# A decoder block with a selective scan: scan units of four state indices by 32 channels, four column tiles of 32 in the sums, step sizes loaded from memory

## The chip, the cores and the metric

The kernel runs on one core of one Trainium2 chip. The metric is the time of one execution on the device in microseconds, the median of several.

## The reference

For 16 sequences of 256 tokens of width 512, a block of three parts, each followed by a layer norm: a selective scan (Mamba-like), a WKV mix, and a feed-forward layer with 8-bit weights. Everything is float32. The change acts in the scan:

```python
E, N = 1024, 16
delta = softplus(x @ wd1.T @ wd2.T + wd2_b)      # step sizes, [B, L, E]
A = -exp(A_log)                                   # [E, N]
Bm, Cm = x @ wB.T, x @ wC.T                       # [B, L, N]
def step(h, inp):                                 # over the 256 tokens
    d_l, b_l, c_l, x_l = inp
    h = exp(d_l[:, :, None] * A) * h + (d_l * x_l)[:, :, None] * b_l[:, None, :]
    y_l = einsum('ben,bn->be', h, c_l)            # sum over the 16 state indices
    return h, y_l
y = (ys + x * W_D) * silu(skip)
```

## The kernel before

Each sequence is one batch of the program, and a batch has 64 slots and 32 scan units, one per two slots. A unit is a tile of 128 partitions by 4 groups by 256 tokens. Its partitions are two state indices times 64 channels, so `delta` and `dx` (step size times x) are copied from their own tiles to both halves of the partitions, and B and C rows are broadcast to 64 partitions each. For a unit ScalarE writes the decays with exp into `ah_ps`, GpSimd writes `u = dx * B`, VectorE scans along the tokens and multiplies by C into `hc`, and TensorE adds the two state indices and, by accumulating eight units, all sixteen, in `y_ps`. The other matmuls (the jobs: projections, norms and feed-forward of neighbouring batches, with 8-block pieces of weights in a ring of six) are spread evenly over the slots, and each engine's program walks the slots in order. TensorE does a slot's share of jobs and then the unit's sum; all DMA is issued in order by one queue engine.

Of the kernel before, what the change touches and what calls it, by code (L numbers as in the profile page):

```python
# [14 lines left out]
QN, QC = 4, 2  # L15
M2, G = N // 2, 2 * QC
UNITS, SLOTS = QN * M2, QN * N
DEEP = 3
FAR, SLOWEST = 1e28, -1e-25
H = P // 2  # L20
EPS = 1e-5
# [122 lines left out]
SOFT = END["dl", 3] + 3  # L144
DX_POOL, DELTA_SP, DX_SP = (SOFT + 5, 2, 18, 34), (SOFT + 2, 0, 15, 31), (SOFT + 4, 1, 17, 33)
SQ_ACT, X_DVE = 6, 6
# [6 lines left out]
LEAVE = 1  # L153
LOAD_BC = (-12, -8, -4, 0)
LOAD_XA, LOAD_XS, STORE = -2 * SLOTS + 10, 32, END["var3", 0] + 7
# [4 lines left out]
def build(nc, w, out):  # L160
    with ExitStack() as ctx:
        def sb(name, shape, dt=FP32):
            return ctx.enter_context(nc.sbuf_tensor(name, shape, dt))
# [4 lines left out]
        def sem(name):  # L168
            return ctx.enter_context(nc.semaphore(name))

        bc_d = nc.dram_tensor("bc_d", [B, N, 2, L], FP32, kind="Internal").ap()
        ffn_d = nc.dram_tensor("ffn_d", [P, F_ALL, P], FP32, kind="Internal").ap()

# [7 lines left out]
        w_d = sb("w_d", [P, EC])  # L181
        neg_a = sb("neg_a", [P, QN * G, M2])
        pick = sb("pick", [P, H])
# [22 lines left out]
        bc = sb("bc", [2 * N, L])  # L206
        bcs = sb("bcs", [P, M2, 2, L])
        e_sb = sb("e_sb", [P, EC, L])
# [31 lines left out]
                 "rms_read half_r refined rn conv "  # L240
                 "in_read silu_x sk_read silu_g d1_read bc_read far delta dx delta_in dx_in "
                 "a u scan hc nsum skip_zero skip_id skip_ready yg r bc_stored x1 x2 x3 stored "
# [7 lines left out]
        rst = {n: sem("s_rstd_" + n) for n in ("var", "var2", "var3")}  # L250
        s_bc = [sem(f"s_bc_in{g}") for g in range(4)]
        s_ring = [sem(f"s_ring{r}") for r in range(RING)]
# [37 lines left out]
        def _(sp):  # L290
# [22 lines left out]

            def delta_halves(b, q):

                sp.wait_ge(s["delta"], at(b, QN, q))
                if b * QN + q > 0:
                    sp.wait_ge(s["delta_in"], 64 * (b * QN + q))
                if b * QN + q >= 2:
                    sp.wait_ge(s["a"], at(b * QN + q - 2, M2, M2 - 1))  # L320
                for to in range(2):
                    for part in range(2):
                        sp.dma_start(delta[to * H:(to + 1) * H, q % 2, part::2, 1:],
                                     half(e_sb, q)[part * H:(part + 1) * H, :, 1:]).then_inc(s["delta_in"], 16)

            def dx_halves(b, q):

                sp.wait_ge(s["dx"], at(b, QN, q))
                if b * QN + q >= 2:
                    sp.wait_ge(s["u"], at(b * QN + q - 2, M2, M2 - 1))  # L330
                for to in range(2):
                    for part in range(2):
                        sp.dma_start(dx[to * H:(to + 1) * H, q % 2, part::2],
                                     v_sb[part * H:(part + 1) * H]).then_inc(s["dx_in"], 16)

# [4 lines left out]

            def load_bc(b, g):
                if g == 0:
                    sp.wait_ge(s["bc_stored"], at(b, 32, 31))
                if b > 0:
                    sp.wait_ge(s["u"], at(b - 1, UNITS, 3 * M2 + 2 * g + 1))
                    sp.wait_ge(s["hc"], at(b - 1, UNITS, 3 * M2 + 2 * g + 1))
                for t in range(2):
                    sp.dma_start(bcs[t * H:(t + 1) * H, 2 * g:2 * g + 2],
                                 bc_d[b, M2 * t + 2 * g:M2 * t + 2 * g + 2].partition_broadcast(H)
                                 ).then_inc(s_bc[g], 16)  # L350

# [20 lines left out]
            for i in range(FIRST, LAST):  # L372
                for k in range(SLOTS):
                    for q in range(QN):
                        b = batch_at(i, k, DELTA_SP[q])
                        if b is not None:
                            delta_halves(b, q)
                        b = batch_at(i, k, DX_SP[q])
                        if b is not None:
                            dx_halves(b, q)  # L380
                    b = batch_at(i, k, END["proj", 0] + BY_DVE)
                    if b is not None:
                        store_bc(b)
                    for g in range(4):
                        b = batch_at(i, k, LOAD_BC[g])
                        if b is not None:
                            load_bc(b, g)
                    for r in DONE_IN.get((i, k), ()):
# [27 lines left out]
        def _(act):  # L416
# [7 lines left out]
            def exp_half(b, k):  # L424
                q, m = divmod(k // 2, M2)
                if k % 2 == 0:
                    if m == 0:
                        act.wait_ge(s["delta_in"], at(b, 64 * QN, 64 * q + 63))
                    if at(b, UNITS, k // 2 - 2) > 0:
                        act.wait_ge(s["hc"], at(b, UNITS, k // 2 - 2))  # L430
                for g in (0, 1) if k % 2 == 0 else (2, 3):
                    ins = nc.scalar.activation(ah_ps[k // 2 % 2][:, g], delta[:, q % 2, g], ACT.Exp,  # L432
                                               scale=neg_a[:, G * q + g, m:m + 1])
                if k % 2:
                    ins.then_inc(s["a"], 1)

            def softplus(b, q):
                act.wait_ge(full["dl"], at(b, QN, q))
                if b > 0 and q == 0:
                    act.wait_ge(s["delta_in"], at(b, 64 * QN, -1))  # L440
                    act.wait_ge(s["dx"], at(b, QN, -1))
                for c in range(QC):
                    ch = QC * q + c
                    ins = nc.scalar.activation(e_sb[:, ch], bank_of("dl", q, b)[:, c], ACT.Softplus,  # L444
                                               bias=wd2_b[:, ch:ch + 1])
                ins.then_inc(s["delta"], 1)
# [186 lines left out]
        def _(dve):  # L633
# [32 lines left out]
            def times_c(b, v):  # L666
                q, m = divmod(v, M2)
                if q == 0 and m % 2 == 0:
                    dve.wait_ge(s_bc[m // 2], at(b, 32, 31))
                dve.wait_ge(s["scan"], at(b, UNITS, v))  # L670
                if at(b, UNITS, same_buffer(v)) > 0:
                    dve.wait_ge(s["nsum"], at(b, UNITS, same_buffer(v)))
                tt(hc[:, v % DEEP], ah_ps[v % 2][:], bcs[:, m, 1:2].to_broadcast([P, G, L]), ALU.mult, s["hc"])

# [181 lines left out]
        def _(pool):  # L856
            nc.gpsimd.memset(pick[:], 0.0).then_inc(s["zero_id"], 1)
            pool.wait_ge(s["zero_id"], 1)
            nc.gpsimd.affine_select(out=pick[:], in_=pick[:], compare_op=ALU.not_equal, fill=1.0, base=0,
                                    pattern=[[-1, H]], channel_multiplier=1).then_inc(s["zero_id"], 1)  # L860
            pool.wait_ge(s["zero_id"], 2)
            nc.gpsimd.affine_select(out=pick[:], in_=pick[:], compare_op=ALU.not_equal, fill=1.0, base=-H,
                                    pattern=[[-1, H]], channel_multiplier=1).then_inc(s["const"], 1)
            nc.gpsimd.memset(skip_d[:], 0.0).then_inc(s["skip_zero"], 1)
# [7 lines left out]
            def times_b(b, v):  # L872
                q, m = divmod(v, M2)
                if m == 0:
                    pool.wait_ge(s["dx_in"], at(b, 64 * QN, 64 * q + 63))
                if q == 0 and m % 2 == 0:
                    pool.wait_ge(s_bc[m // 2], at(b, 32, 31))
                if at(b, UNITS, same_buffer(v)) > 0:
                    pool.wait_ge(s["scan"], at(b, UNITS, same_buffer(v)))
                tt(u[:, v % DEEP], dx[:, q % 2], bcs[:, m, 0:1].to_broadcast([P, G, L]), ALU.mult, s["u"])  # L880

            def delta_x(b, q):
                pool.wait_ge(s["delta"], at(b, QN, q))
                if b * QN + q > 0:
                    pool.wait_ge(s["dx_in"], 64 * (b * QN + q))
                if q == 0:
                    pool.wait_ge(s["silu_x"], at(b, 1))
                tt(v_sb[:], half(e_sb, q), half(xc[b % 2], q), ALU.mult, s["dx"])
# [70 lines left out]
        def _(pe):  # L959
# [83 lines left out]
            for i in range(FIRST, LAST):  # L1043
                for k in range(SLOTS):
# [9 lines left out]
                    if 0 <= i < B and k % 2:  # L1054
# [8 lines left out]
                        pe.wait_ge(s["hc"], at(i, UNITS, v))  # L1063
                        for to in range(2):
                            ins = nc.tensor.matmul(y_ps[to * H:(to + 1) * H], pick[:], hc[:, v % DEEP, to::2],  # L1065
                                                   start=False, stop=(n == M2 - 1))
# [53 lines left out]
```

## Time and profile before

| | |
|---|---|
| time, median of 3 runs | 3054.06 us (3053.72 to 3056.85) |
| profiled execution: time, span | 3056.22 us, 3054.1 us |
| TensorE (PE) busy | 2739.7 us, 90% |
| VectorE (DVE) busy | 2528.9 us, 83% |
| GpSimd (POOL) busy | 1860.0 us, 61% |
| ScalarE (ACT) busy | 1794.6 us, 59% |
| DMA queue, share of 16 engines | 45.0% |
| bytes moved | 402.37 MB, mean 132 GB/s |
| granted clock of TensorE, mean | 0.94 |

The busy shares are averages over the whole span; which engine sets the pace of a stretch is read from the chain of work that ended last and from the busy times of that stretch.

### The profile page before, as it was taken

How to read it: one execution, taken by the hardware profiler on the slowest of the kernel's cores; microseconds unless marked ns; L12 is line 12 of the kernel's file. 1: busy time of each engine (PE TensorE's matmuls, PEld its weight loads, DVE VectorE, ACT ScalarE, POOL GpSimd, SP SyncE). 2: the span in 40 equal slices, each digit the busy share in tenths (PEclk: the TensorE clock that was granted, in tenths of full speed). 3: DMA queues.
4: the chain of work that ended last, by engine and by line, in shares of the span. 5: the costliest groups of instructions: out<-in, count | busy, mean ns of one | idle time of the engine just before them, and what ended most of it. 6: DMA issues, size and time to landing. Idle time of an engine off the chain costs nothing.

```text
span 3054.1 us, 33639 instructions
## 1 busy us (share of the span) xinstructions
PE 2739.7 (90%) x11264; PEld 1841.8 (60%) x11264; DVE 2528.9 (83%) x1876; ACT 1794.6 (59%) x3833; POOL 1860.0 (61%) x937
## 2 busy tenths in 40 slices
PE   5777698998989899898989989898998989898898
PEld 4334266666666566666666666665766666564677
DVE  0798988989888898988889798889989888999731
ACT  4655666575666657566665656656575665655231
POOL 2867585665757567674756757576675756656210
PEclk8788799999999999999999999999999999998999
DMA  3655344535444363544436354353635434353232
GB/s 109 188 171 158 105 122 125 164 113 160 121 122 130 109 178 111 158 135 118 135 109 174 114 152 125 111 148 113 176 119 146 125 116 142 113 146 100 90 124 93
DMA packets 174876, 402.37 MB, mean 132 GB/s; under 512 B 22001, under 2 KB 88305, under 8 KB 174705
## 3 DMA queue, kind: packets, MB, share of 16 engines
q1 hardware_dynamic: 174704, 400.23, 45.0%
q8 instruction: 90, 1.47, 0.2%
q14 instruction: 82, 0.66, 0.1%
HBM read 315.60 MB, written 17.56 MB: 109 GB/s over the span
## 4 chain that ended last, share of the span: by engine, by line
PE 58%; DVE 13%; ACT 8%; issue 8%; DVEq 0%; POOLq 0%; ACTq 0%
PE job_ps L965 46%; PE y_ps L1065 10%; DVE ah_ps L664 4%; ACT ah_ps L432 2%; DVE xs L655 2%; DVE hc L655 2%; DVE pp_den L720 2%; DVE e_num L655 2%; DVE h_sb L658 1%; PE y_ps L1061 1%; ACT h_sb L625 1%; ACT taps L499 1%; DVE aa L747 1%; ACT L627 1%; ACT h_sb L529 1%
## 5 line engine op out<-in xcount | busy, mean ns | idle before, releaser
L870 POOL TENSOR_TENSOR u<-dx,bcs 128x1024 f32<-128x1024 f32 x512 | 1280.2, 2501 | 817.0 <-DVE ah_ps L664 810.0
L664 DVE TENSOR_TENSOR_SCAN ah_ps<-ah_ps,u 128x1024 f32<-128x1024 f32 x512 | 1170.3, 2286 | 256.0 <-ACT ah_ps L432 255.5
L432 ACT ACTIVATE ah_ps<-delta,neg_a 128x256 f32<-128x256 f32 x2048 | 865.0, 467 | 705.8 <-DVE hc L655 669.8
L965 PE MATMUL job_ps<-xs,ring 128*128 128x256 f32 x2816 | 687.6, 398 | 45.3 <-DVE xs L655 45.3
L965 PEld LDWEIGHTS job_ps<-xs,ring 128*128 128x128 f32 x2816 | 542.3, 198 | 255.2 <-issue 131.8
L1065 PE MATMUL y_ps<-hc,pick 128*64 128x512 f32 x2048 | 588.7, 655 | 89.7 <-DVE hc L655 89.7
L655 DVE TENSOR_TENSOR hc<-ah_ps,bcs 128x1024 f32<-128x1024 f32 x512 | 622.9, 1217 | 11.7
L965 PE MATMUL job_ps<-rn,ring 128*128 128x256 f32 x2048 | 499.2, 391 | 16.9 <-issue 11.6
L965 PEld LDWEIGHTS job_ps<-rn,ring 128*128 128x128 f32 x2048 | 384.7, 193 | 168.9 <-issue 114.5
L965 PE MATMUL job_ps<-h_sb,ring 128*128 128x256 f32 x1408 | 331.4, 385 | 0.0
L965 PEld LDWEIGHTS job_ps<-h_sb,ring 128*128 128x128 f32 x1408 | 260.5, 190 | 101.0 <-issue 68.2
L870 POOL TENSOR_TENSOR xc<-xc,taps 128x512 f32<-128x512 f32 x192 | 256.3, 1335 | 75.6 <-ACT xc L501 65.6
L1065 PEld LDWEIGHTS y_ps<-hc,pick 128*64 128x64 f32 x2048 | 105.3, 140 | 295.1 <-DVE hc L655 154.2
L965 PE MATMUL job_ps<-yg,ring 128*128 128x256 f32 x1024 | 239.9, 385 | 4.3 <-DVE yg L655 4.3
L965 PEld LDWEIGHTS job_ps<-yg,ring 128*128 128x128 f32 x1024 | 189.4, 190 | 77.1 <-issue 48.7
L499 ACT ACTIVATE taps<-job_ps,conv_w 128x253 f32<-128x253 f32 (+2 forms) x384 | 152.9, 475 | 79.7 <-POOL xc L870 68.6
L965 PE MATMUL job_ps<-d,wd 128*128 128x256 f32 x256 | 92.2, 511 | 104.2 <-DVE h_sb L658 100.1
L529 ACT ACTIVATE h_sb<-job_ps,s_gate 128x256 f32<-128x256 f32 x176 | 74.5, 469 | 119.9 <-PE job_ps L965 119.8
L965 PEld LDWEIGHTS job_ps<-d,wd 128*128 128x128 f32 x256 | 61.7, 254 | 136.6 <-issue 125.2
L870 POOL TENSOR_TENSOR xs<-xs,rstd_var 128x1024 f32<-128x1024 f32 x16 | 37.8, 2364 | 135.4 <-ACT rstd_var L486 135.4
L444 ACT ACTIVATE e_sb<-job_ps,wd_b 128x256 f32<-128x256 f32 x128 | 51.6, 474 | 109.7 <-PE job_ps L965 109.5
L658 DVE SCALAR_TENSOR_TENSOR h_sb<-job_ps,s_up,h_sb 128x256 f32<-128x256 f32 x176 | 75.2, 470 | 38.0 <-ACT h_sb L625 26.8
(93 smaller groups left out, 2531.6 us busy)
## 6 DMA issues: line engine op xcount, KB each, us to landing
ring<-ffn_d SPq DMA_DIRECT2D x224, 512.0 KB, 3.5
ring<-in_blocks SPq DMA_DIRECT2D x208, 512.0 KB, 4.3
bcs<-bc_d SPq DMA_DIRECT2D x128, 256.0 KB, 4.2
dx<-v_sb SPq DMA_DIRECT2D x256, 128.0 KB, 4.3
delta<-e_sb SPq DMA_DIRECT2D x256, 127.5 KB, 3.7
ring<-ffn_d SPq DMA_DIRECT2D x32, 384.0 KB, 4.0
xa<-in_x SPq DMA_DIRECT2D x16, 512.0 KB, 4.6
h_sb<-in_ffn SPq DMA_DIRECT2D x16, 512.0 KB, 4.7
```

What stands on the lines that cost most here:

```text
L432: ins = nc.scalar.activation(ah_ps[k // 2 % 2][:, g], delta[:, q % 2, g], ACT.Exp, scale=neg_a[:, G * q + g, m:m + 1])
L444: ins = nc.scalar.activation(e_sb[:, ch], bank_of("dl", q, b)[:, c], ACT.Softplus, bias=wd2_b[:, ch:ch + 1])
L499: nc.scalar.activation(taps[:, tap, c, lag:], bank[:, c, 0:L - lag], ACT.Identity, scale=conv_w[:, ch, tap:tap + 1])
L529: ins = nc.scalar.activation(h_sb[:, c], bank_of("gate", idx, b)[:, n], ACT.Identity, scale=s_gate[:, c:c + 1])
L625: nc.scalar.activation(h_sb[:], h_sb[:], ACT.Silu).then_inc(s["silu_f"], 1)
L655: nc.vector.tensor_tensor(out_, a, b_, op).then_inc(s_out, 1)
L658: return nc.vector.scalar_tensor_tensor(out_, a, sc, b_, op0, op1)
L664: nc.vector.tensor_tensor_scan(ah, ah, flat(u[:, v % DEEP]), 0.0, ALU.mult, ALU.add).then_inc(s["scan"], 1)
L720: ins = nc.vector.tensor_tensor_scan(pp_den[:, c], decay[:, ch:ch + 1].to_broadcast([P, L]), xs[b % NX][:, ch], NEG, ALU.add, ALU.max)
L870: nc.gpsimd.tensor_tensor(out_, a, b_, op).then_inc(s_out, 1)
L965: return nc.tensor.matmul(to, lhs, rhs, start=(k == 0), stop=(k == n - 1))
L1065: ins = nc.tensor.matmul(y_ps[to * H:(to + 1) * H], pick[:], hc[:, v % DEEP, to::2], start=False, stop=(n == M2 - 1))
```

## The change

The partitions of a unit become four state indices times 32 channels, and its groups cover 128 channels (one chunk `e` of eight) instead of 256. The number of units and their size stay. A chunk of `delta` and `dx` now serves four units instead of eight. Both are first stored to DRAM and then loaded chunk by chunk into the four quarters of the partitions; B and C come in one load per quarter into two alternating tiles. The sum of a unit is four matmul calls of 32 output partitions and 256 columns instead of two of 64 output partitions and 512 columns. All four `dx` products of a batch are formed before its first unit.

```diff
-M2, G = N // 2, 2 * QC
-UNITS, SLOTS = QN * M2, QN * N
+T, M4 = 4, N // 4
+G, UNITS, SLOTS = P // 32, E // P * M4, QN * N
+M2 = UNITS // QN
 DEEP = 3
 FAR, SLOWEST = 1e28, -1e-25
-H = P // 2
+H = P // T
...
-DX_POOL, DELTA_SP, DX_SP = (SOFT + 5, 2, 18, 34), (SOFT + 2, 0, 15, 31), (SOFT + 4, 1, 17, 33)
+DX_POOL = tuple(SOFT + 5 + 2 * q for q in range(QN))
+STORE_DELTA, STORE_DX = SOFT + 2, tuple(SOFT + 4 + 2 * q for q in range(QN))
+LOAD_DELTA = tuple(max(SOFT + 3 + e, 8 * e - 9) for e in range(EC))
+LOAD_DX = tuple(max(SOFT + 5 + e, 8 * e - 10) for e in range(EC))
...
-LOAD_BC = (-12, -8, -4, 0)
+LOAD_BC = END["proj", 0] + 5
...
+        delta_d = nc.dram_tensor("delta_d", [2, P, EC, L], FP32, kind="Internal").ap()
+        dx_d = nc.dram_tensor("dx_d", [2, P, EC, L], FP32, kind="Internal").ap()
...
-        bcs = sb("bcs", [P, M2, 2, L])
+        bcs = [sb(f"bcs{m}", [P, M4, 2, L]) for m in range(2)]
...
-            def delta_halves(b, q):
-
-                sp.wait_ge(s["delta"], at(b, QN, q))
-                if b * QN + q > 0:
-                    sp.wait_ge(s["delta_in"], 64 * (b * QN + q))
-                if b * QN + q >= 2:
-                    sp.wait_ge(s["a"], at(b * QN + q - 2, M2, M2 - 1))
-                for to in range(2):
-                    for part in range(2):
-                        sp.dma_start(delta[to * H:(to + 1) * H, q % 2, part::2, 1:],
-                                     half(e_sb, q)[part * H:(part + 1) * H, :, 1:]).then_inc(s["delta_in"], 16)
-
-            def dx_halves(b, q):
-
+            def store_delta(b):
+                sp.wait_ge(s["delta"], at(b, QN, QN - 1))
+                if b >= 2:
+                    sp.wait_ge(s["delta_in"], 64 * EC * (b - 1))
+                sp.dma_start(delta_d[b % 2], e_sb[:]).then_inc(s["delta_out"], 16)
+
+            def store_dx(b, q):
                 sp.wait_ge(s["dx"], at(b, QN, q))
-                if b * QN + q >= 2:
-                    sp.wait_ge(s["u"], at(b * QN + q - 2, M2, M2 - 1))
-                for to in range(2):
-                    for part in range(2):
-                        sp.dma_start(dx[to * H:(to + 1) * H, q % 2, part::2],
-                                     v_sb[part * H:(part + 1) * H]).then_inc(s["dx_in"], 16)
+                if b >= 2 and q == 0:
+                    sp.wait_ge(s["dx_in"], 64 * EC * (b - 1))
+                sp.dma_start(half(dx_d[b % 2], q), v_sb[:]).then_inc(s["dx_out"], 16)
+
+            def load_chunk(to, src, b, e, first, out_done, used, in_done):
+
+                n = b * EC + e
+                sp.wait_ge(*out_done)
+                if n > 0:
+                    sp.wait_ge(in_done, 64 * n)
+                if n >= 2:
+                    sp.wait_ge(used, M4 * (n - 1))
+                for t in range(T):
+                    sp.dma_start(to[t * H:(t + 1) * H, e % 2, :, first:],
+                                 src[b % 2, :, e, first:].rearrange("(g c) l -> c g l", c=H)).then_inc(in_done, 16)
...
-            def load_bc(b, g):
-                if g == 0:
-                    sp.wait_ge(s["bc_stored"], at(b, 32, 31))
-                if b > 0:
-                    sp.wait_ge(s["u"], at(b - 1, UNITS, 3 * M2 + 2 * g + 1))
-                    sp.wait_ge(s["hc"], at(b - 1, UNITS, 3 * M2 + 2 * g + 1))
-                for t in range(2):
-                    sp.dma_start(bcs[t * H:(t + 1) * H, 2 * g:2 * g + 2],
-                                 bc_d[b, M2 * t + 2 * g:M2 * t + 2 * g + 2].partition_broadcast(H)
-                                 ).then_inc(s_bc[g], 16)
+            def load_bc(b):
+                sp.wait_ge(s["bc_stored"], at(b, 32, 31))
+                if b >= 2:
+                    sp.wait_ge(s["u"], at(b - 2, UNITS, UNITS - 1))
+                    sp.wait_ge(s["hc"], at(b - 2, UNITS, UNITS - 1))
+                for t in range(T):
+                    sp.dma_start(bcs[b % 2][t * H:(t + 1) * H],
+                                 bc_d[b, M4 * t:M4 * t + M4].partition_broadcast(H)).then_inc(s_bc[b % 2], 16)
...
-                    act.wait_ge(s["delta_in"], at(b, 64 * QN, -1))
+                    act.wait_ge(s["delta_out"], 16 * b)
...
-                    ins = nc.scalar.activation(ah_ps[k // 2 % 2][:, g], delta[:, q % 2, g], ACT.Exp,
-                                               scale=neg_a[:, G * q + g, m:m + 1])
+                    ins = nc.scalar.activation(ah_ps[k // 2 % 2][:, g], delta[:, e % 2, g], ACT.Exp,
+                                               scale=neg_a[:, G * e + g, m:m + 1])
...
-                tt(hc[:, v % DEEP], ah_ps[v % 2][:], bcs[:, m, 1:2].to_broadcast([P, G, L]), ALU.mult, s["hc"])
+                tt(hc[:, v % DEEP], ah_ps[v % 2][:], bcs[b % 2][:, v % M4, 1:2].to_broadcast([P, G, L]), ALU.mult, s["hc"])
...
-                tt(u[:, v % DEEP], dx[:, q % 2], bcs[:, m, 0:1].to_broadcast([P, G, L]), ALU.mult, s["u"])
+                tt(u[:, v % DEEP], dx[:, e % 2], bcs[b % 2][:, m, 0:1].to_broadcast([P, G, L]), ALU.mult, s["u"])
...
-                    pool.wait_ge(s["dx_in"], 64 * (b * QN + q))
+                    pool.wait_ge(s["dx_out"], 16 * (b * QN + q))
...
-                        for to in range(2):
-                            ins = nc.tensor.matmul(y_ps[to * H:(to + 1) * H], pick[:], hc[:, v % DEEP, to::2],
+                        for g in range(G):
+                            ins = nc.tensor.matmul(y_ps[g * H:(g + 1) * H, n // M4], pick[:], hc[:, v % DEEP, g],
                                                    start=False, stop=(n == M2 - 1))
...
-        "a_log": get(t + "A_log").reshape(QN * G, H, M2, 2).transpose(3, 1, 0, 2).reshape(P, QN * G, M2),
+        "a_log": get(t + "A_log").reshape(EC * G, H, T, M4).transpose(2, 1, 0, 3).reshape(P, EC * G, M4),
```

## Rows read from the trace of the kernel before

**Rows 1.** The chain that ended last, one unit: start us, duration us, what.

```profile
1448.97 4.08 PE job_ps L965 x18
1453.05 1.01 PE y_ps L1065 x4
```

**Rows 2.** Busy time of each engine in two stretches, core 0; columns in the header.

```profile
core 0: us, PE busy (x) PEld busy (x) DVE busy (x) ACT busy (x) POOL busy (x), PEclk, DMA share, GB/s
1424.00:1504.00 80.00, 80.00 (x347) 56.23 (x348) 75.06 (x58) 45.30 (x99) 52.36 (x25) 1.00 0.62 175
1522.00:1549.00 27.00, 26.40 (x102) 17.35 (x103) 23.75 (x16) 14.03 (x36) 20.47 (x11) 0.88 0.57 166
```

**Rows 3.** The page: the sum's matmuls, then DMA issues (KB each, us to landing).

```profile
L1065 PE MATMUL y_ps<-hc,pick 128*64 128x512 f32 x2048 | 588.7, 655 | 89.7 <-DVE hc L655 89.7
...
dx<-v_sb SPq DMA_DIRECT2D x256, 128.0 KB, 4.3
delta<-e_sb SPq DMA_DIRECT2D x256, 127.5 KB, 3.7
```

More of the change, by code:

```diff
@@ L181, in build @@
         w_d = sb("w_d", [P, EC])
-        neg_a = sb("neg_a", [P, QN * G, M2])
+        neg_a = sb("neg_a", [P, EC * G, M4])
         pick = sb("pick", [P, H])
@@ L240, in build @@
                  "rms_read half_r refined rn conv "
-                 "in_read silu_x sk_read silu_g d1_read bc_read far delta dx delta_in dx_in "
+                 "in_read silu_x sk_read silu_g d1_read bc_read far delta delta_out dx dx_out delta_in dx_in "
                  "a u scan hc nsum skip_zero skip_id skip_ready yg r bc_stored x1 x2 x3 stored "
@@ L250, in build @@
         rst = {n: sem("s_rstd_" + n) for n in ("var", "var2", "var3")}
-        s_bc = [sem(f"s_bc_in{g}") for g in range(4)]
+        s_bc = [sem(f"s_bc_in{m}") for m in range(2)]
         s_ring = [sem(f"s_ring{r}") for r in range(RING)]
@@ L373, in _ @@
                 for k in range(SLOTS):
+                    b = batch_at(i, k, STORE_DELTA)
+                    if b is not None:
+                        store_delta(b)
                     for q in range(QN):
-                        b = batch_at(i, k, DELTA_SP[q])
+                        b = batch_at(i, k, STORE_DX[q])
                         if b is not None:
-                            delta_halves(b, q)
-                        b = batch_at(i, k, DX_SP[q])
+                            store_dx(b, q)
+                    for e in range(EC):
+                        b = batch_at(i, k, LOAD_DELTA[e])
                         if b is not None:
-                            dx_halves(b, q)
+                            load_chunk(delta, delta_d, b, e, 1, (s["delta_out"], at(b, 16, 15)), s["a"], s["delta_in"])
+                        b = batch_at(i, k, LOAD_DX[e])
+                        if b is not None:
+                            load_chunk(dx, dx_d, b, e, 0, (s["dx_out"], 16 * (b * QN + e // QC + 1)), s["u"], s["dx_in"])
                     b = batch_at(i, k, END["proj", 0] + BY_DVE)
@@ L383, in _ @@
                         store_bc(b)
[L384 to L387, printed above, removed]
+                    b = batch_at(i, k, LOAD_BC)
+                    if b is not None:
+                        load_bc(b)
                     for r in DONE_IN.get((i, k), ()):
@@ L424, in exp_half @@
             def exp_half(b, k):
-                q, m = divmod(k // 2, M2)
+                e, m = divmod(k // 2, M4)
                 if k % 2 == 0:
                     if m == 0:
-                        act.wait_ge(s["delta_in"], at(b, 64 * QN, 64 * q + 63))
+                        act.wait_ge(s["delta_in"], 64 * (b * EC + e + 1))
                     if at(b, UNITS, k // 2 - 2) > 0:
@@ L666, in times_c @@
             def times_c(b, v):
-                q, m = divmod(v, M2)
-                if q == 0 and m % 2 == 0:
-                    dve.wait_ge(s_bc[m // 2], at(b, 32, 31))
+                if v == 0:
+                    dve.wait_ge(s_bc[b % 2], 64 * (b // 2 + 1))
                 dve.wait_ge(s["scan"], at(b, UNITS, v))
@@ L858, in _ @@
             pool.wait_ge(s["zero_id"], 1)
[L859 to L863, printed above, removed]
+            for t in range(T):
+                ins = nc.gpsimd.affine_select(out=pick[:], in_=pick[:], compare_op=ALU.not_equal, fill=1.0, base=-H * t,
+                                              pattern=[[-1, H]], channel_multiplier=1)
+                ins.then_inc(s["zero_id" if t < T - 1 else "const"], 1)
+                if t < T - 1:
+                    pool.wait_ge(s["zero_id"], t + 2)
             nc.gpsimd.memset(skip_d[:], 0.0).then_inc(s["skip_zero"], 1)
@@ L872, in times_b @@
             def times_b(b, v):
-                q, m = divmod(v, M2)
+                e, m = divmod(v, M4)
                 if m == 0:
-                    pool.wait_ge(s["dx_in"], at(b, 64 * QN, 64 * q + 63))
-                if q == 0 and m % 2 == 0:
-                    pool.wait_ge(s_bc[m // 2], at(b, 32, 31))
+                    pool.wait_ge(s["dx_in"], 64 * (b * EC + e + 1))
+                if v == 0:
+                    pool.wait_ge(s_bc[b % 2], 64 * (b // 2 + 1))
                 if at(b, UNITS, same_buffer(v)) > 0:
                     pool.wait_ge(s["scan"], at(b, UNITS, same_buffer(v)))
-                tt(u[:, v % DEEP], dx[:, q % 2], bcs[:, m, 0:1].to_broadcast([P, G, L]), ALU.mult, s["u"])
+                tt(u[:, v % DEEP], dx[:, e % 2], bcs[b % 2][:, m, 0:1].to_broadcast([P, G, L]), ALU.mult, s["u"])
             def delta_x(b, q):
@@ L1092, in rows @@
         return a.reshape(-1, P, a.shape[1]).transpose(1, 0, 2)
-    def pairs(a):
-        return a.reshape(M2, 2, -1).transpose(1, 0, 2).reshape(N, -1)
     def tokens(a):
@@ L1103 @@
         "blocks": blocks(get(t + "in_w"), get(t + "skip_w"), get(t + "out_w"), get(t + "wd1")),
-        "wbc": cols(np.concatenate([pairs(get(t + "wB")), pairs(get(t + "wC"))])), "wd2": get(t + "wd2").T,
+        "wbc": cols(np.concatenate([get(t + "wB"), get(t + "wC")])), "wd2": get(t + "wd2").T,
         "norm_w": vec(get(t + "norm_w")), "conv_w": rows(get(t + "conv_w")),
         "conv_b": vec(get(t + "conv_b")), "wd2_b": vec(get(t + "wd2_b")), "w_d": vec(get(t + "W_D")),
-        "a_log": get(t + "A_log").reshape(QN * G, H, M2, 2).transpose(3, 1, 0, 2).reshape(P, QN * G, M2),
+        "a_log": get(t + "A_log").reshape(EC * G, H, T, M4).transpose(2, 1, 0, 3).reshape(P, EC * G, M4),
         "decay": vec(get(c + "time_decay")), "first": vec(get(c + "time_first")),
```

## The prediction

> In steady state a batch takes 176 us. The chain of waits shows a long part of it bound by TensorE: in order it runs 18 job matmuls in 4.08 us (0.227 us each) and then the four sum matmuls of a unit in 1.01 us [rows 1]. Between 1415 and 1549 us about 22 of the batch's 32 units lie on that chain; for the rest ScalarE and VectorE set the pace (softplus, the second scan, table loads), and the change leaves that work as it is.
>
> The sum of one unit is now eight matmuls of 256 columns instead of four of 512. Four of 512 one after the other would need 8 x 0.227 = 1.81 us; they took 1.01, though each is listed with 655 ns [rows 1, 3], so two column tiles already run side by side. If four of 32 do too, a unit needs about 2 x 0.227 + 0.1 = 0.55 us, 0.46 less; 22 units give 10.1 us per batch.
>
> Not all of that comes out. While TensorE was busy 80.00 of 80 us, VectorE was busy 75.06, and in the next stretch 23.75 of 27 [rows 2]; VectorE's work is unchanged and becomes the floor. I take 4 us from the first stretch and 2 from the second: 6 us per batch, 96 us over 16 batches, 2958 us. I give back a few microseconds for traffic.
>
> Traffic grows: delta and dx are replicated four times rather than twice and pass through memory; bcs halves [rows 3]. That is 11 MB per batch where it was 6, beside weight loads in a stretch whose DMA share is already 0.62 at 175 GB/s [rows 2], which would be 282 GB/s at a full share.
>
> The strongest way to the other side: a chunk pair of 1 MB occupies 3.7 us at that rate, and if half of it starves TensorE of weights, eight pairs cost 14.8 us per batch against 10.1 saved, and the time is about 3130 us.
>
> I predict 2965 us, 8 times in 10 within 2895 to 3040; faster 0.84, same 0.05, slower 0.11.

## The result and the profile after

The changed kernel took 3100.94 us (median, 3099.68 to 3103.8) against 3054.73 us before on the same chip: slower, ratio 1.015 with a 95% interval of 1.0138 to 1.0162. It was forecast at 2965 us.

| | before | after |
|---|---|---|
| time, median | 3054.73 us | 3100.94 us |
| span of the profiled execution | 3054.1 us | 3097.9 us |
| first scan unit (its multiply by C) starts | 86.8 us | 96.1 us |
| VectorE busy / idle in the span | 2528.9 / 525.2 us | 2589.7 / 508.2 us |
| granted clock of TensorE, mean | 0.940 | 0.919 |

The page after: busy time by engine, the DMA queue, the sum's matmuls, and the issues of the two tensors.

```profile
PE 2567.7 (83%) x13312; PEld 1850.0 (60%) x13312; DVE 2589.7 (84%) x1876; ACT 1793.9 (58%) x3833; POOL 1864.0 (60%) x939
...
q1 hardware_dynamic: 252784, 484.02, 53.6%
...
L1077 PE MATMUL y_ps<-hc,pick 128*32 128x256 f32 x4096 | 358.1, 419 | 195.3 <-DVE hc L667 195.0
...
dx<-dx_d SPq DMA_DIRECT2D x512, 128.0 KB, 3.8
delta<-delta_d SPq DMA_DIRECT2D x512, 127.5 KB, 3.8
```

The sums did shrink, from 588.7 us of TensorE [rows 3] to 358.1, and TensorE's busy share fell from 90% to 83%. The idle time ahead of them grew from 89.7 [rows 3] to 195.3 us, waiting for VectorE. What TensorE saved it mostly spent waiting.

The next fence is the chain that ended last, one unit after the change, in the columns of [rows 1].

```profile
2649.08 0.57 PE y_ps L1077 x8
2649.65 4.08 PE job_ps L977 x18
```

A run of 18 jobs takes 4.08 us as before, and a sum 0.57 us where it had taken 1.01; 361 of the 411 sums that TensorE ran without a wait took 0.57. The same scan units as in [rows 2] now take these two stretches, in the same columns.

```profile
1446.55:1530.65 84.10, 76.04 (x421) 56.25 (x420) 78.62 (x58) 44.09 (x97) 54.06 (x26) 1.00 0.63 195
1548.49:1573.40 24.91, 24.30 (x127) 18.06 (x128) 24.77 (x16) 14.47 (x36) 18.88 (x10) 0.93 0.67 182
```

The second stretch lost 2.1 us. The first grew by 4.1 us, though TensorE was busy 4.0 us less in it; VectorE was busy 3.6 us more.

A table worked out from the traces shows where: the time from the start of one unit's multiply by C on VectorE to the next one's, by the unit's number in its batch, mean of batches 2 to 13 (units and batches are counted from 0). Gaps left out differ by at most 0.32 us between the five kernels; a name such as `e2b_ev` or `pp_den` is a tile of the WKV mix. The last three columns are the experiments of the next section.

| after unit | before | changed | sum halved, else before | changed, products spread | changed, two product tiles |
|---|---|---|---|---|---|
| 0 | 6.77 | 7.80 | 7.80 | 7.80 | 7.80 |
| 8, 9, 10 | 20.20 | 19.11 | 19.09 | 19.10 | 19.09 |
| 14 | 8.17 | 9.27 | 8.18 | 8.18 | 9.26 |
| 16 | 6.48 | 4.06 | 4.59 | 4.65 | 4.06 |
| 27, 28 | 11.27 | 10.62 | 11.27 | 11.27 | 11.27 |
| 29 | 5.83 | 9.80 | 5.83 | 5.83 | 6.04 |
| 31 | 8.11 | 9.19 | 8.11 | 8.11 | 9.19 |
| a batch, all 32 | 179.0 | 181.6 | 176.8 | 176.8 | 178.4 |

Where the sum alone is shorter (third column of times), mainly the gaps after units 8 to 10 and after unit 16 shrink, by 3.0 us in all, and the gap after unit 0 grows by 1.0. The largest step of the changed kernel is the 4.0 us after unit 29. The timeline of VectorE there in batch 8, first before the change (start us, us, engine, line, operation, tiles; in brackets the idle time ahead of it and who ended it):

```profile
1620.89 1.23 DVE L655 TENSOR_TENSOR hc<-ah_ps,bcs 128x1024 f32<-128x1024 f32 x1
1622.03 0.87 DVE L658 SCALAR_TENSOR_TENSOR xs<-job_ps,s_down,xs 128x256 f32<-128x256 f32 x2
1622.81 1.22 DVE L747 TENSOR_TENSOR_SCAN aa<-e1b,e2b_ev 128x512 f32<-128x512 f32 x1
1623.94 2.27 DVE L664 TENSOR_TENSOR_SCAN ah_ps<-ah_ps,u 128x1024 f32<-128x1024 f32 x1
```

Then the same place after the change:

```profile
1644.63 1.22 DVE L667 TENSOR_TENSOR hc<-ah_ps,bcs 128x1024 f32<-128x1024 f32 x1
1645.78 0.86 DVE L670 SCALAR_TENSOR_TENSOR xs<-job_ps,s_down,xs 128x256 f32<-128x256 f32 x2
1648.83 3.35 DVE L758 TENSOR_TENSOR_SCAN aa<-e1b,e2b_ev 128x512 f32<-128x512 f32 x1 [2.19 <-POOL e2b_ev L882]
1652.10 2.27 DVE L676 TENSOR_TENSOR_SCAN ah_ps<-ah_ps,u 128x1024 f32<-128x1024 f32 x1
```

And GpSimd's timeline after the change, same columns:

```profile
1637.80 1.27 POOL L882 TENSOR_TENSOR v_sb<-e_sb,xc 128x512 f32<-128x512 f32 x1 [6.33 <-DMA dx_d<-v_sb]
1639.02 2.82 POOL L882 TENSOR_TENSOR u<-dx,bcs 128x1024 f32<-128x1024 f32 x1
1646.30 1.27 POOL L882 TENSOR_TENSOR v_sb<-e_sb,xc 128x512 f32<-128x512 f32 x1 [4.45 <-DMA dx_d<-v_sb]
1647.52 1.27 POOL L882 TENSOR_TENSOR e2b_ev<-e2b_ev,v_in 128x512 f32<-128x512 f32 x1
1648.75 2.35 POOL L882 TENSOR_TENSOR u<-dx,bcs 128x1024 f32<-128x1024 f32 x1
1651.06 2.18 POOL L882 TENSOR_TENSOR v_sb<-e_sb,xc 128x512 f32<-128x512 f32 x1
```

GpSimd may not overwrite its one product tile `v_sb` until the store to memory has landed; it stands still for 6.33 and 4.45 us, and the WKV product `e2b_ev` behind it comes late. VectorE's scan `aa` needs it, waits 2.19 us, and then runs while GpSimd works without a break: 3.35 us instead of 1.22. Part of the wait is a late issue: the product of 1637.80 ended at 1639.07, and its store was issued only behind eight loads and a weight piece, at 1640.70. The larger part, 5.6 us, passed between this issue and the next product, which the landing of the store released; the page has 2.8 us as the median from issue to landing for these stores. On average the first two stores of a batch took 6.2 and 5.6 us to land and the last two 2.6 and 2.4; why is not shown.

```profile
1635.58 2.71 SPq L341 DMA_DIRECT2D delta<-delta_d  x4
1638.40 1.79 SPq L341 DMA_DIRECT2D dx<-dx_d  x4
1640.29 0.38 SPq L318 DMA_DIRECT2D ring<-ffn_d  x1
1640.70 0.44 SPq L330 DMA_DIRECT2D dx_d<-v_sb  x1
```

### The profile page after: what moved, and what is told of

It reads as the page before. It is cut to its first block and busy times, and to the rows that moved or that the text cites. A ratio compares the mean times of both kernels' runs of the same rounds, so it can differ in the third digit from the quotient of the medians.

```text
span 3097.9 us, 38458 instructions
## 1 busy us (share of the span) xinstructions
PE 2567.7 (83%) x13312; PEld 1850.0 (60%) x13312; DVE 2589.7 (84%) x1876; ACT 1793.9 (58%) x3833; POOL 1864.0 (60%) x939
## 2 busy tenths in 40 slices
DMA packets 252978, 486.47 MB, mean 157 GB/s; under 512 B 30448, under 2 KB 162288, under 8 KB 248688
## 3 DMA queue, kind: packets, MB, share of 16 engines
q1 hardware_dynamic: 252784, 484.02, 53.6%
## 5 line engine op out<-in xcount | busy, mean ns | idle before, releaser
L667 DVE TENSOR_TENSOR hc<-ah_ps,bcs 128x1024 f32<-128x1024 f32 x512 | 622.7, 1216 | 9.9
L977 PE MATMUL job_ps<-rn,ring 128*128 128x256 f32 x2048 | 518.6, 401 | 63.0 <-issue 56.7
L1077 PE MATMUL y_ps<-hc,pick 128*32 128x256 f32 x4096 | 358.1, 419 | 195.3 <-DVE hc L667 195.0
L977 PEld LDWEIGHTS job_ps<-rn,ring 128*128 128x128 f32 x2048 | 392.9, 198 | 182.9 <-issue 125.6
L1077 PEld LDWEIGHTS y_ps<-hc,pick 128*32 128x32 f32 x4096 | 86.1, 111 | 389.1 <-DVE hc L667 257.1
L977 PE MATMUL job_ps<-yg,ring 128*128 128x256 f32 x1024 | 253.3, 400 | 52.1 <-DVE yg L667 52.1
L977 PEld LDWEIGHTS job_ps<-yg,ring 128*128 128x128 f32 x1024 | 195.9, 198 | 111.2 <-DVE yg L667 58.1
L882 POOL TENSOR_TENSOR v_sb<-e_sb,xc 128x512 f32<-128x512 f32 x64 | 94.0, 1469 | 176.7 <-DMA dx_d<-v_sb 159.7
L731 DVE TENSOR_TENSOR_SCAN pp_den<-decay,xs 128x256 f32<-128x256 f32 x64 | 120.7, 1925 | 0.0
```

What stands on the lines that cost most here:

```text
L667: nc.vector.tensor_tensor(out_, a, b_, op).then_inc(s_out, 1)
L731: ins = nc.vector.tensor_tensor_scan(pp_den[:, c], decay[:, ch:ch + 1].to_broadcast([P, L]), xs[b % NX][:, ch], NEG, ALU.add, ALU.max)
L882: nc.gpsimd.tensor_tensor(out_, a, b_, op).then_inc(s_out, 1)
L977: return nc.tensor.matmul(to, lhs, rhs, start=(k == 0), stop=(k == n - 1))
L1077: ins = nc.tensor.matmul(y_ps[g * H:(g + 1) * H, n // M4], pick[:], hc[:, v % DEEP, g], start=False, stop=(n == M2 - 1))
```

## The experiments

All three ran on one chip, against 3052.59 us for the kernel before.

**The shorter sum alone.** The kernel before, with two of a unit's four groups summed; it leaves out half of the sum.

```diff
-nc.tensor.matmul(y_ps[to * H:(to + 1) * H], pick[:], hc[:, v % DEEP, to::2],
+nc.tensor.matmul(y_ps[to * H:(to + 1) * H, n % QC], pick[:], hc[:, v % DEEP, to + 2 * (n % QC)],
```

> The kernel before with one part of the change alone, a shorter sum: of each unit only two of the four groups are summed (two matmul calls of 256 columns instead of 512), so TensorE saves the same 0.43 us per unit; half of the sum is left out, nothing else is touched. Theory A (VectorE paces the units and TensorE's lead is held in buffers, so only VectorE's rare waits for a sum go, 45 us over the whole span before): 3005 to 3025 us. Rival (TensorE paces 22 of 32 units, as the prediction had it): 2900 to 2970 us.

Measured: 3027.61 us, ratio 0.9923 (0.9906 to 0.994), 25.0 us faster. TensorE's busy time fell by 190 us. VectorE's waits for a sum, first before and then in this run (us in all, times, longest):

```profile
DVE yg L655 <- PE y_ps L1065: 45.2, 27, 3.4
```

```profile
DVE yg L655 <- PE y_ps L1065: 7.1, 8, 1.2
```

That is 38.1 us less waiting. One WKV operation of VectorE got slower, first before, then here (busy us, mean ns, idle before):

```profile
L655 DVE TENSOR_TENSOR xs<-xs,e_num 128x512 f32<-128x512 f32 x32 | 30.0, 937 | 0.0
```

```profile
L655 DVE TENSOR_TENSOR xs<-xs,e_num 128x512 f32<-128x512 f32 x32 | 43.4, 1357 | 0.0
```

In batch 8 TensorE lets go of `rn` earlier, GpSimd's next `u` starts 0.54 us ahead of this operation instead of 0.35 us behind its start, and it takes 2.36 us instead of 0.93. 38.1 - 13.4 = 24.7 us, close to the 25.0 between the medians. The two profiled executions differ by 29.1 us: VectorE's idle time fell by 40.8 and its busy time grew by 11.7, so these two items make up most of it. The rival, that TensorE paces 22 units, falls; the time lies 2.6 us above the range of theory A, and without the 13.4 us of the slowed operation it would lie inside.

**The products dx spread out again.** The changed kernel with the products and their stores at the old places.

```diff
-DX_POOL = tuple(SOFT + 5 + 2 * q for q in range(QN))
-STORE_DELTA, STORE_DX = SOFT + 2, tuple(SOFT + 4 + 2 * q for q in range(QN))
+DX_POOL = (SOFT + 5, 2, 18, 34)
+STORE_DELTA, STORE_DX = SOFT + 2, (SOFT + 4, 1, 17, 33)
```

> The changed kernel with the four products dx of a batch formed and stored at the slots where the kernel before formed them (one before the batch, three within it), not all before its first unit; the column tiles and the loads from memory stay. Theory B (the products stand close together on GpSimd, each waits for the store of the one before, and the WKV products behind them come late to VectorE, 4.0 us per batch between units 29 and 30): 64 us go, 3025 to 3050 us, and the gap of 9.8 us there falls to about 5.8. Rival C (traffic: more bytes, late weights, a lower granted clock): 3085 to 3105 us.

Measured: 3033.98 us, ratio 0.994 (0.9925 to 0.9955): 67.0 us less than the changed kernel (65 by the two ratios, as the kernel before took 2.1 us longer beside the changed one), and faster than the kernel before. The gap after unit 29 is back at 5.83 us. Its page:

```profile
PE 2541.0 (84%) x13312; PEld 1836.2 (61%) x13312; DVE 2542.6 (84%) x1876; ACT 1793.7 (59%) x3833; POOL 1858.6 (61%) x939
...
q1 hardware_dynamic: 252784, 484.02, 55.4%
```

It moves the same 484.02 MB as the changed kernel, and its batch takes 176.8 us, as long as that of the kernel with half a sum and the old traffic. So the traffic by itself costs nothing in the steady state, and theory C falls, its lower clock included: the granted clock of 0.928 is below the 0.940 of the kernel before, in a faster kernel. Whether the loads lengthen the way of the stores where the products stand close together was not tested by itself. The 6.4 us by which it is slower than that kernel lie at the start: its first unit begins at 93.5 us instead of 86.8.

**Two product tiles.** The changed kernel, products where the change put them, `v_sb` doubled.

```diff
-        v_sb = sb("v_sb", [P, QC, L])
+        v_sb = [sb(f"v_sb{m}", [P, QC, L]) for m in range(2)]
...
-                if b * QN + q > 0:
-                    pool.wait_ge(s["dx_out"], 16 * (b * QN + q))
+                if b * QN + q > 1:
+                    pool.wait_ge(s_out[q % 2], 16 * (2 * b + q // 2))
```

> The changed kernel with two tiles for the products dx in turn, so that a product waits for the store before the last; the products stay where the change put them. If GpSimd's wait for the store is what delays the WKV products: 3030 to 3060 us, GpSimd's waits for that store fall from 160 us to under 40. If the crowding of four products itself delays them: 3080 us or more with those waits gone. Rival C (traffic): 3090 to 3105 us.

Measured: 3056.44 us, ratio to before 1.001 (1.0001 to 1.0019): 44.5 us less than the changed kernel (42 by the two ratios). GpSimd's waits for the store, in the changed kernel and here:

```profile
POOL v_sb L882 <- DMA dx_d<-v_sb: 159.7, 33, 8.1
```

```profile
POOL v_sb L883 <- DMA dx_d<-v_sb: 70.8, 28, 6.5
```

The waits were not under 40 us, but the gap after unit 29 is back to 6.04 us. What stays are the 1.1 us after units 14 and 31. There a product stood beside VectorE's WKV operations before; now GpSimd's next `u` starts at once and covers most of them. In batch 8 the second `pp_den` scan after unit 14 takes 2.77 us instead of 1.69, and `rstd_a` after unit 31 2.46 instead of 1.38, in this kernel as in the changed one. So less waiting for the store gave back 42 to 45 of the 65 to 67 us. Most of the rest is the new order of GpSimd's work by the gaps; no run tested that part by itself, and 70.8 us of GpSimd's waits for the store were still there.

## Why the prediction was wrong

**The main cause.** The change forms all four products dx of a batch ahead of its units, through one tile that each product must find stored. GpSimd runs its program in order, so it stood waiting for those stores 159.7 us in all, and the WKV products behind them came late to VectorE, on whose operations the scan units follow one another: the gap between two units of each batch grew from 5.83 to 9.80 us on average, 53.6 us over the whole run. Of this VectorE spent 22.6 us waiting for the late product; 29.0 us are the scan behind it, which then ran beside GpSimd's work and took longer. With the products and their stores put back to their old places alone, column tiles and memory loads kept, the kernel took 3033.98 us instead of 3100.94. With a second product tile alone it took 3056.44 us. The prediction's sum had no term for this: it priced the way through memory by its bytes, and not by what the producer of the tile waits for.

**How the miss adds up.** The forecast was 89 us faster, the result 46 slower. Halving the sum on TensorE in the kernel before was worth 25 us instead of 89; storing first and loading then, beside such a shorter sum, cost 6.4 us; the new places of the products cost 65. 64 + 6.4 + 65 is the whole difference of 135 us.

**Step that failed first: "22 of 32 units lie on TensorE's chain, so each gives 0.46 us".** The chain of waits, followed back from the end, did run through TensorE for 93 us without a break, and TensorE was busy 80.00 us of 80. But a chain says what an engine did, not what others would do if it were quicker. TensorE was behind VectorE in a queue with three product buffers, and VectorE seldom had to wait for the sums: 45.2 us in the whole span before the change, 27 times, against the 162 us claimed before any deduction (22 x 0.46 x 16). No wait of VectorE for a free product buffer stands in that list of waits, which was the row to read. Half a sum on TensorE in the kernel before, a saving of the same size without the rest of the change, gave 25.0 us; of the 38.1 us of waits that went, an operation of VectorE that now overlapped a GpSimd multiply gave back 13.4. The batch was also longer than the 176 us that the prediction started from: 179.0 us before the change.

The Trainium skill, in "Perfetto Trace Analysis", section "Identifying the Most-Contended Engine", says that a matmul busy share is not a good measure of how close TensorE is to its roofline, and names the busy share of the weight loads as one to use instead. The trace agrees that the matmul share said too much: TensorE's matmuls were busy 90% of the span before the change and its weight loads 60%, and 190 us less of matmul time was worth 25.

**The floor was sized wrongly too.** I let VectorE's idle 5 us of 80 come free, and took 4 of them. Only 0.94 us of them were a wait for a sum of TensorE; 1.44 were a wait for ScalarE's decays, and the rest lay in gaps of under 0.15 us each. VectorE's two waits in these 80 us before the change (start us, us, what; in brackets the wait ahead of it and who ended it):

```profile
1475.00 2.30 DVE L664 TENSOR_TENSOR_SCAN ah_ps<-ah_ps,u 128x1024 f32<-128x1024 f32 x1 [1.44 <-ACT ah_ps L432]
1497.77 0.69 DVE L655 TENSOR_TENSOR yg<-y_ps,gate 128x512 f32<-128x512 f32 x1 [0.94 <-PE y_ps L1065]
```

In the changed kernel with its products back at their old places, the same units took 80.26 us instead of 80.00; the multiply of VectorE that a GpSimd multiply now overlaps took 2.36 us there instead of 0.93. In the shorter stretch I took 2 us, and it gave 2.0 (25.03 instead of 27.00): there VectorE had waited 3.12 us for a sum.

**"VectorE's work is unchanged" was wrong in time, though not in work.** It executed the same 1876 instructions and was busy 60.8 us longer; its idle time fell by 17.0; the difference is the 43.8 us of the span. `aa` and `pp_den` are scans of the WKV mix, `rstd_a` belongs to a norm. These three read two tensors from SBUF and took longer; the multiply by C into `hc` reads one of its two from PSUM and did not. First before the change, then after it (busy us, mean ns, idle before):

```profile
L720 DVE TENSOR_TENSOR_SCAN pp_den<-decay,xs 128x256 f32<-128x256 f32 x64 | 104.0, 1664 | 0.0
L747 DVE TENSOR_TENSOR_SCAN aa<-e1b,e2b_ev 128x512 f32<-128x512 f32 x32 | 47.1, 1471 | 0.0
L658 DVE SCALAR_TENSOR_TENSOR rstd_a<-ms_a,rstd_a 128x256 f32<-128x256 f32 x16 | 21.2, 1323 | 0.6
L655 DVE TENSOR_TENSOR hc<-ah_ps,bcs 128x1024 f32<-128x1024 f32 x512 | 622.9, 1217 | 11.7
```

```profile
L731 DVE TENSOR_TENSOR_SCAN pp_den<-decay,xs 128x256 f32<-128x256 f32 x64 | 120.7, 1925 | 0.0
L758 DVE TENSOR_TENSOR_SCAN aa<-e1b,e2b_ev 128x512 f32<-128x512 f32 x32 | 76.0, 2376 | 22.6 <-POOL e2b_ev L882 22.6
L670 DVE SCALAR_TENSOR_TENSOR rstd_a<-ms_a,rstd_a 128x256 f32<-128x256 f32 x16 | 33.2, 2074 | 0.5
L667 DVE TENSOR_TENSOR hc<-ah_ps,bcs 128x1024 f32<-128x1024 f32 x512 | 622.7, 1216 | 9.9
```

It also goes the other way: the scan `bb_dr`, from which GpSimd's work moved away, fell from 2284 to 1809 ns. Instance by instance in the trace after, `rstd_a` took 0.43 us in the 3 without any GpSimd work beside them and 2.45 in the 13 that such work mostly covered; the multiply by C took 1.22 us in the 42 without and in the 465 covered alike. The Trainium skill, in "SBUF — State Buffer", section "Who interferes with whom", says that a VectorE instruction with two SBUF inputs contends with a GpSimd instruction that reads SBUF, and one with at most one SBUF input outside the two-port modes does not. The trace agrees: 1.22 us became 3.35 for an `aa` scan beside GpSimd, and 1217 ns stayed 1216 for the multiply by C. With the products back at their old places `aa`, `pp_den` and `rstd_a` took 1469, 1687 and 1325 ns again; that the overlap lengthens them is read from the traces of five kernels, and no run changed the overlap and nothing else.

**What held.** Four column tiles of 32 do run abreast: the step of the sum on TensorE fell from 1.01 to 0.57 us, against 0.55 forecast; eight matmuls one after the other, at the 0.227 us of a job matmul, would need 1.81.

**The way to the other side was the wrong one.** I feared that loads of 1 MB chunk pairs would starve TensorE of weights, at 3130 us; the kernel did get slower, but not by this. The traffic came (402.37 to 486.47 MB), the landing time of a weight piece rose from 4.3 to 5.6 us in one of its forms, and the kernel that has all this traffic but its products at the old places ran a batch in 176.8 us, the same as the kernel before with half a sum and the old traffic. Storing first and loading then costs only once, 6.6 us ahead of the first unit.

## What to carry to other kernels

Before pricing a shorter operation, read who waits for what it makes: here VectorE waited 45.2 us for the sums, 38.1 of them went, and the time fell by 25.0, while the engine's busy share and its part of the backward chain promised the 96 to 162 us of the prediction. When a copy is changed into a store and a load, look at the tile it leaves from: with one buffer, its producer waits for the store (159.7 us here), and on an in-order engine all later work waits with it. Work moved in time on GpSimd changed the length of VectorE's operations: a shift of under 1 us took back 13.4 of 38.1 us in one run, and the shift of the products lengthened one scan by 29.0 us in all.

## What the runs showed of the hardware that was not expected

- Two operations of VectorE with both inputs in SBUF took much longer while GpSimd was working: 0.93 to 2.36 us for a 128x512 multiply, 1.22 to 3.35 us for a 128x512 scan. So making TensorE faster lengthened this multiply of VectorE by 13.4 us in all in the run with half a sum.
- 84 MB more traffic on the DMA queue (400.23 to 484.02 MB, share 46.9% to 55.4%) left the batch time at 176.8 us: the kernel before with half a sum against the changed kernel with its products at the old places.
- Eight matmuls of 32 columns by 256 with their weight loads took 0.57 us on TensorE's chain, four of 64 by 512 1.01 us: half of this would be 0.505, so the larger number of smaller tiles cost about 0.06 us.
